# Two-layer language tower: attention values taken from the normalised tokens as split parts, the selector built elsewhere, the row gathers earlier

## The chip, the cores and the metric

One core of a Trainium2 chip runs the whole program in one launch. The metric is the device time of one execution in microseconds (us). TensorE (PE) multiplies matrices, VectorE (DVE), ScalarE (ACT) and GpSimd (POOL) work on elements, SyncE (SP) issues plain DMAs. Each engine takes its own instructions in order and waits on semaphores.

## The reference, cut to what matters

2048 token rows of 64 numbers are gathered from a table. Two layers follow: layer 0 has a Mamba block and a tree of small linear maps, layer 1 has causal attention with 8 heads and a mixture of 16 experts. What the change touches is the start and the attention. The kernel's program, in short:

```
h0 = table[rows]                                   # 2048 x 64
n0 = layernorm(h0);  h1 = h0 + n0                  # n0 goes through a second layernorm into the Mamba block
...
x  = layernorm(h1)                                 # the tokens that attention sees, 2048 x 64
for each head: q = x Wq + bq; k = x Wk + bk; v = x Wv + bv        # 64 wide each
    p = exp(q k' / 8 - rowmax), causal;  o = (p v) / sum(p)
h3 = h1 + concat(o) Wu + bu
```

## The kernel before

Tokens lie 128 to a tile, 16 tiles, in four chunks of 512. There is no planner: the order on each engine is the order in which the program is written, and semaphores with counts tie the engines together.

The opening. SyncE loads the ids and the Mamba weights. VectorE turns ids into row numbers (L1410 to L1420). GpSimd fills constants (L563 to L581), then issues sixteen gathers of 128 rows (L586), then builds the rest of the constants, `sel` last (L609, three selections over a 96x4096 bf16 table). `sel` serves as the selector that broadcasts rows in the Mamba block (L823) and in the experts. VectorE does two layernorms on each half of the tokens (`layernorm`, L1384 to L1406, called twice at L1437 to L1445), with a square root by ScalarE (L1150) in the middle of each. TensorE turns the halves (L744), ScalarE moves them on (L1182).

Layer 0's tree ends at about 396 us. Results go to memory and GpSimd gathers them back (L676), VectorE normalises each half (L1686 on), TensorE turns them into `xt`.

The attention. Heads go in pairs (`pair`), a head in four units (h, ic), ic being the chunk of 512 queries; unit ic has 4(ic+1) steps k, one for each tile of 128 keys, so a head has 40 steps. The last four steps of a unit lie on the diagonal and have 512, 384, 256 and 128 columns. A step is: `scores_turned` (L982, L983, in `F32R`, the rounded fp32 type of one pass), Exp on ScalarE (L1312) into one of four buffers `pt`, and three steps later `values` (L999), a plain fp32 matmul with `vh`, 65 columns wide (64 values and a column of ones for the denominator). Beside it TensorE computes the scores of the next unit for the row maxima (`scores_max`, L958), VectorE reduces them (L1714), and the maximum goes back through TensorE (`turn_max`, L970) into a row of q (L1728). Only then do the turned scores of the next unit begin. `project` (L1007) multiplies a unit's result with the head's Wu, and VectorE adds it to `h3` (L1737 to L1750).

The next head's q and k come by chunks in steps 4 and 8 of the units ic = 2 and 3 (`PREP`): TensorE `prep` (L942), ScalarE's two copies of high parts ahead of that step's Exp (L1292, L1293), VectorE's low parts (L1698, L1700), GpSimd's copies (L701, L703). The values of all heads are computed once ahead of the loops (L1019, 16 matmuls, copied by L1299), and GpSimd copies a head's part (L688).

Of the kernel before, what the change touches and what calls it, by code (L numbers as in the profile page):

```python
# [21 lines left out]
F32 = mybir.dt.float32  # L22
# [4 lines left out]
ALU = mybir.AluOpType  # L27
# [24 lines left out]
def tower_kernel(nc, a, out):  # L52
# [35 lines left out]
    with ExitStack() as ctx:  # L88
# [57 lines left out]
        sel = sb("sel", [96, 32, P], BF16)  # L146
        iota_e = sb("iota_e", [P, NE])
# [76 lines left out]
        s_const = sem("constants_ready")  # L224
        s_wm = sem("mamba_weights_loaded")
# [117 lines left out]
        wu = sb("wu", [E + 1, NH, E + 1])  # L343
        bub = sb("bub", [P, E])
        wh = sb("wh", [P, 2, 2, E])
        wuh = sb("wuh", [E + 1, 2, E + 1])
# [11 lines left out]
        vall = part("attention", [P, NT, NH * E])  # L358
        vh = part("attention", [P, 2, NT, E + 1])
# [6 lines left out]
        ot = sb("ot", [E + 1, BANK])  # L366
# [4 lines left out]
        s_vp = sem("v_projected")  # L371
        s_va = sem("v_in_sbuf")
        s_nir = sem("nident_r_ready")
        s_vh = sem("head_v_copied")
# [10 lines left out]
        s_ex = sem("exp_done")  # L385
        s_av = sem("av_step")
# [73 lines left out]
        VB = (3, 4, 6)  # L460
# [100 lines left out]
        def _(pool):  # L561
# [10 lines left out]
            st.did(pool.memset(wu[:, :, :], 0.0))  # L572
            st.after()

            st.did(pool.memset(wu[E:E + 1, :, E:E + 1], 1.0))
            st.after()
# [14 lines left out]
            pool.memset(zeros, 0.0).then_inc(s_zero, 1)  # L591
            st.did(pool.memset(onesb[:, :], 1.0))
# [14 lines left out]
            for part in range(3):  # L607
                st.after()
# [78 lines left out]
            def head_values(h, slot):  # L687
                pool.tensor_copy(vh[:, slot, :, 0:E], vall[:, :, h * E:(h + 1) * E]).then_inc(s_vh, 1)  # L688
# [1237 lines left out]
```

## Time and profile before

| what | value |
|---|---|
| runs | 1156.8, 1157.79, 1161.26 us, median 1157.79 |
| the profiled execution | 1158.22 us, of which its span is 1155.9 us |
| TensorE busy | 904.7 us, 3911 instructions |
| VectorE busy | 708.2 us |
| ScalarE busy | 499.8 us |
| GpSimd busy | 309.6 us |
| TensorE's granted clock, mean | 0.914 of 2.4 GHz |

Busy times overlap, and the share of an engine over the whole span says little where stages have different bounds; the stages have to be read one by one. A granted clock of 1.0 is 2.4 GHz, 0.5 is 1.2 GHz.

### The profile page before, as it was taken

The numbers are of one execution on the slowest core, as the hardware profiler recorded it, in microseconds if no ns is written. First come the engines' busy times: TensorE is split into PE (matmuls) and PEld (weight loads), VectorE is DVE, ScalarE is ACT, GpSimd is POOL, SyncE is SP. The second block draws the span as 40 slices with busy tenths as digits, with TensorE's granted clock in tenths as the row PEclk, the third lists the DMA queues.
The fourth block names the chain that finished last, engine by engine and source line by source line (L and its number), as shares of the span: only waits on it lengthen the run. The fifth ranks groups of instructions, "written<-read, shape, count | busy, mean of one in ns | idle before, by whom it ended". The sixth has DMA issues, their size and how long they took to land.

```text
span 1155.9 us, 13489 instructions
## 1 busy us (share of the span) xinstructions
PE 904.7 (78%) x3911; PEld 524.0 (45%) x3912; DVE 708.2 (61%) x1264; ACT 499.8 (43%) x895; POOL 309.6 (27%) x308
## 2 busy tenths in 40 slices
PE   0276888750599629999999999999999999548883
PEld 0122222230599614556555554555555555245552
DVE  4748999849556465637546363554627554358786
ACT  1246666632144215443434434344443433338673
POOL 7503666502766242010100001001000100105442
PEclk9986999965779759999999999999999999769997
DMA  2500000090100000000000000000000000000000
GB/s 21 123 0 1 0 1 1 1 158 15 61 11 14 16 16 1 1 1 2 1 0 0 0 0 0 0 0 0 0 0 1 1 1 1 0 1 1 0 0 18
DMA packets 32132, 13.47 MB, mean 12 GB/s; under 512 B 27154, under 2 KB 30359, under 8 KB 32090
## 3 DMA queue, kind: packets, MB, share of 16 engines
q1 hardware_dynamic: 30554, 11.29, 4.9%
q0 software_dynamic: 1536, 1.67, 1.0%
q8 instruction: 19, 0.31, 0.1%
q14 instruction: 23, 0.19, 0.1%
HBM read 9.52 MB, written 3.44 MB: 11 GB/s over the span
## 4 chain that ended last, share of the span: by engine, by line
PE 57%; POOL 13%; DVE 11%; issue 8%; ACT 8%; DMA 1%; POOLq 0%; ACTq 0%; DVEq 0%
PE ps L999 19%; POOL arena L621 7%; PE ps L958 6%; PE ps L982 6%; PE ps L983 5%; PE ps L914 5%; ACT late L1221 3%; PE ps L942 3%; PE ps L1007 2%; PE ps L895 2%; POOL qk L728 2%; POOL slots_x L650 1%; PE ps L1019 1%; POOL late L586 1%; POOL cen L676 1%
## 5 line engine op out<-in xcount | busy, mean ns | idle before, releaser
L1714 DVE TENSOR_REDUCE mx<-ps 128x1 f32<-128x512 f32 (+2 forms) x320 | 177.4, 604 | 111.2 <-PE ps L958 70.0
L982 PE MATMUL ps<-qk 128*128 128x512 f32 (+1 forms) x320 | 170.5, 533 | 8.6 <-ACT cen L1312 8.6
L999 PE MATMUL ps<-cen,arena 128*65 128x512 f32 (+1 forms) x320 | 154.2, 571 | 0.0
L958 PE MATMUL ps<-qk 128*128 128x512 f32 (+2 forms) x320 | 132.6, 472 | 8.8 <-DVE qk L1728 6.9
L999 PE MATMUL ps<-sq,arena 128*65 128x512 f32 (+2 forms) x320 | 125.5, 486 | 0.0
L1312 ACT ACTIVATE sq<-ps 128x512 f32<-128x512 f32 (+2 forms) x160 | 78.5, 490 | 107.1 <-PE ps L983 63.3
L1312 ACT ACTIVATE cen<-ps 128x512 f32<-128x512 f32 (+1 forms) x160 | 89.0, 575 | 77.6 <-PE ps L986 50.5
L701 POOL CAST qk<-qk 64x512 fp32r<-64x512 f32 x32 | 19.5, 610 | 372.7 <-ACT qk L1293 372.7
L983 PE MATMUL ps<-qk 128*128 128x512 f32 (+1 forms) x320 | 116.7, 365 | 0.0
L621 POOL TENSOR_TENSOR arena<-arena,late 128x512 f32<-128x512 f32 x64 | 81.0, 1267 | 99.2 <-DVE arena L1497 68.3
L814 PE MATMUL ps<-arena,ident 128*128 128x512 f32 x128 | 72.4, 648 | 21.8 <-POOL arena L621 21.7
L982 PEld LDWEIGHTS ps<-qk 128*128 128x128 f32 x320 | 61.7, 193 | 56.6 <-issue 30.5
L744 PE MATMUL ps<-ident,xn 128*64 128x128 f32 x64 | 14.9, 421 | 87.1 <-DVEq L1445 35.4
L958 PEld LDWEIGHTS ps<-qk 128*128 128x128 f32 x320 | 58.6, 189 | 50.1 <-issue 26.2
L1497 DVE TENSOR_TENSOR_SCAN arena<-ps,arena 128x512 f32<-128x512 f32 x64 | 80.7, 1262 | 0.0
L983 PEld LDWEIGHTS ps<-qk 128*128 128x128 f32 x320 | 60.8, 190 | 28.5 <-issue 25.6
L1698 DVE SCALAR_TENSOR_TENSOR qk<-ps,qk 64x512 fp32r<-64x512 f32 x32 | 21.9, 684 | 69.3 <-ACT qk L1293 68.9
L728 POOL TENSOR_TENSOR qk<-arena,qk 128x512 fp32r<-128x512 f32 x32 | 45.3, 1414 | 70.5 <-ACT qk L1347 66.1
L1221 ACT ACTIVATE late<-ps 128x512 f32<-128x512 f32 x64 | 38.2, 597 | 43.0 <-POOL arena L621 42.3
L663 POOL TENSOR_TENSOR arena<-arena 128x768 f32 (+1 forms) x32 | 48.6, 1542 | 25.2 <-PE ps L895 21.0
L1876 DVE TENSOR_TENSOR arena<-arena,ps 128x512 f32<-128x512 f32 x64 | 42.7, 681 | 18.0 <-ACT arena L1360 16.6
L1105 PE MATMUL ps<-qk 128*128 128x512 f32 x128 | 52.7, 497 | 0.8 <-POOL qk L728 0.8
(310 smaller groups left out, 1704.4 us busy)
## 6 DMA issues: line engine op xcount, KB each, us to landing
w2a_raw<-in_L_ffn_w2s SPq DMA_DIRECT2D x7, 512.0 KB, 8.2
w<-in_L_ffn_w SPq DMA_DIRECT2D x3, 512.0 KB
slots_x<-arena SPq DMA_DIRECT2D x4, 304.0 KB, 3.1
arena<-slots_x SPq DMA_DIRECT2D x1, 912.0 KB, 4.7
w2a_raw<-in_L_ffn_w2s SPq DMA_DIRECT2D x2, 256.0 KB, 5.9
slots_y<-sq SPq DMA_DIRECT2D x4, 128.0 KB, 2.4
slots_y<-xn SPq DMA_DIRECT2D x4, 128.0 KB, 2.4
out_h<-xn SPq DMA_DIRECT2D x1, 512.0 KB, 3.6
```

The costliest lines, as they stand in the source:

```text
L621: pool.tensor_tensor(hc[:, g % 4, :], hs[:, g % DS, :], c_sb[:, g % 2, :], ALU.mult).then_inc(s_hc, 1)
L728: pool.tensor_tensor(hp[:, 1, g % HR, :], hg[:, g % 4, :], hp[:, 0, g % HR, :].bitcast(F32), ALU.subtract).then_inc(s_hlp, 1)
L814: pe.matmul(ps[:, 6 + c % 2, :], ident[:, :], hc[:, g % 4, :], start=False, stop=(k == DS - 1))\
L914: m = pe.matmul(ps[:, 2 + k, tb * 2 * E:(tb + 1) * 2 * E], zr[:, (2 * k + t) % 4, q, b, :], w[:, bass.ds(o, 2 * E)], start=(q == 0), stop= ...
L958: m = pe.matmul(ps[:, g % 3, 0:w], q1[:, h, q0:q0 + P], k1[:, h, jc * BANK:jc * BANK + w], start=True, stop=jc < ic)
L982: pe.matmul(ps[:, bank, lo:BANK], k1[:, h, k * P:(k + 1) * P], q1[:, h, qs], start=True, stop=False)
L983: m = pe.matmul(ps[:, bank, lo:BANK], k2[:, h, k * P:(k + 1) * P], q2[:, h, qs], start=False, stop=k < 4 * ic)
L999: m = pe.matmul(ps[0:E + 1, 6, lo:BANK], vh[:, h, k, :], pt[g % 4][:, lo:BANK], start=(k == 0), stop=(k == 4 * ic + 3))
L1221: act.activation(c_sb[:, g % 2, :], ps[:, 2 + g % 2, :], ACT.Copy).then_inc(s_cc, 1)
L1312: act.activation(pt[g % 4][:, lo:BANK], ps[:, 3 + g % 2, lo:BANK], ACT.Exp).then_inc(s_ex, 1)
L1497: dve.tensor_tensor_scan(hs[:, k, :], ps[:, 4 + g % 2, :], dbu[:, g % 2, :], hs[:, k, BANK - 1:BANK] if c else 0.0, ALU.mult, ALU.add).the ...
L1714: dve.tensor_reduce(mx[:, n % 2, r, jc:jc + 1], ps[:, g % 3, 0:w], AX_X, ALU.max).then_inc(s_mxd, 1)
```

## The change

1. The value projection goes. The attention weights multiply the normalised tokens themselves, and Wv and Wu of a head are multiplied on the chip once (two rounds of eight small matmuls with a copy between). A token's row loses one column to the ones column; `vdrop` takes care of that.
2. The table `vx` (128 columns a tile: rounded high parts of 63 columns and the ones, then their low parts) is made once by GpSimd for all heads. `values` is two rounded passes of 128 columns, one with the high part of Exp (`phi`), one with the low part (`plo`).
3. ScalarE computes each Exp twice, rounded into `phi` and plain into `pt`; GpSimd subtracts them into `plo` (`exp_lo`), once a step. GpSimd's copies of the next head's q and k move into its step loop.
4. The row gathers move ahead of GpSimd's constants; fills of `wu` and `sel` go. `sel` is written by ScalarE from 96x32 entries that VectorE prepares.
5. The two layernorms of a half become one function, in which the second one's variance is worked out from the first one's.

```diff
             pool.sem_inc(s_wpad, 1)
-            for t in (identb, mask_q, mask_k, nident):
-                st.did(pool.memset(t[:, :], 0.0))
-            st.did(pool.memset(sel[:, :, :], 0.0))
-            st.did(pool.iota(iota_e[:, :], [[1, NE]], base=0, channel_multiplier=0,
-                             allow_small_or_imprecise_dtypes=True))
             pool.wait_ge(s_rows, 1)
...
             pool.memset(zeros, 0.0).then_inc(s_zero, 1)
+            for t in (identb, mask_q, mask_k, nident):
+                st.did(pool.memset(t[:, :], 0.0))
...
-            for part in range(3):
-                st.after()
-                st.did(pool.affine_select(out=sel[:, :, :], in_=sel[:, :, :], compare_op=ALU.not_equal,
-                                          fill=1.0, base=-32 * part, pattern=[[-1, 32], [0, P]],
-                                          channel_multiplier=1))
...
+            def exp_lo(g, lo):
+
+                if g:
+                    pool.wait_ge(s_pl, g)
+                pool.wait_ge(s_ex, g + 1 + SEED)
+                if g >= 4:
+                    pool.wait_ge(s_av, g - 3 + SEED)
+                pool.tensor_tensor(plo[:, g % 4, lo:BANK], pt[g % 4][:, lo:BANK], phi[:, g % 4, lo:BANK].bitcast(F32),
+                                   ALU.subtract).then_inc(s_pl, 1)
...
+            for h, tiles in enumerate(HALVES):
+                pool.wait_ge(s_xn, 4 + h)
+                xv, vv = xn[:, tiles, 0:E - 1], vx[:, tiles, :]
+                if h:
+                    pool.wait_ge(s_vh, h)
+                st.did(pool.tensor_copy(vv[:, :, 0:E - 1], xv))
+                st.after()
+                pool.tensor_tensor(vv[:, :, E:2 * E - 1], xv, vv[:, :, 0:E - 1].bitcast(F32), ALU.subtract).then_inc(s_vh, 1)
...
+                    for k in range(4 * (ic + 1)):
+                        if h + 1 < NH:
+                            if ic == 1 and k == 1:
+
+                                pool.wait_ge(s_pl, g)
+                                pool.wait_ge(s_hd, h * NCH + SEED)
+                                weights(h + 1, (h + 1) % 2)
+                            if k - 2 in PREP.get(ic, {}):
+                                pool.wait_ge(s_pl, g)
+                                copies(h + 1, (h + 1) % 2, PREP[ic][k - 2])
+                        exp_lo(g, max(0, k - 4 * ic) * P)
+                        g += 1
...
+            for h in range(NH):
+                m = pe.matmul(ps[0:E, 6, h * E:(h + 1) * E], wv[0:E + 1, h * E:(h + 1) * E], vdrop[:, :],
+                              start=True, stop=True)
+            m.then_inc(s_vw, 1)
+            pe.wait_ge(s_vwt, 1)
+            for h in range(NH):
+                m = pe.matmul(ps[0:E, 7, h * E:(h + 1) * E], ot[0:E, h * E:(h + 1) * E], wu[0:E, h, 0:E],
+                              start=True, stop=True)
+            m.then_inc(s_vw, 1)
...
                 pe.wait_ge(s_ex, p * NSTEP + g + 1 + SEED)
-                m = pe.matmul(ps[0:E + 1, 6, lo:BANK], vh[:, h, k, :], pt[g % 4][:, lo:BANK],
-                              start=(k == 0), stop=(k == 4 * ic + 3))
-                m.then_inc(s_av, 1)
+                pe.matmul(ps[:, 6, lo:BANK], vx[:, k, :], phi[:, g % 4, lo:BANK], start=(k == 0), stop=False)
+                pe.wait_ge(s_pl, p * NSTEP + g + 1)
+                pe.matmul(ps[:, 6, lo:BANK], vx[:, k, :], plo[:, g % 4, lo:BANK], start=False, stop=last)\
+                  .then_inc(s_av, 1)
...
-                for t in range(c * TPC, (c + 1) * TPC):
-                    if t >= 3:
-                        pe.wait_ge(s_va, t - 2)
-                    pe.matmul(ps[:, VB[t % 3], :], xt[:, t * P:(t + 1) * P], wv[:, :], start=True, stop=True)\
-                      .then_inc(s_vp, 1)
...
+            act.wait_ge(s_selm, 1)
+            act.activation(sel[:, :, :], selm[:, :].unsqueeze(2).to_broadcast([96, 32, P]), ACT.Copy).then_inc(s_sel, 1)
...
+                        act.activation(phi[:, g % 4, lo:BANK], ps[:, 3 + g % 2, lo:BANK], ACT.Exp)
                         act.activation(pt[g % 4][:, lo:BANK], ps[:, 3 + g % 2, lo:BANK], ACT.Exp).then_inc(s_ex, 1)
...
+            st.did(dve.tensor_scalar(vdrop[:, 0:E - 1], ident[0:E + 1, 0:E - 1], ident[0:E + 1, E - 1:E], None, ALU.subtract))
+            st.did(dve.tensor_copy(vdrop[:, E - 1:E], ident[0:E + 1, E:E + 1]))
```

The fused layernorm on VectorE, from its first square root on:

```
dve.wait_ge(s_std, 2 * h + 1)
st.did(dve.reciprocal(stat[:, 4, tiles], stat[:, 3, tiles]))
...
st.did(dve.tensor_tensor(stat[:, 5, tiles], stat[:, 4, tiles], stat[:, 4, tiles], ALU.mult))
...
st.did(dve.tensor_tensor(stat[:, 5, tiles], stat[:, 5, tiles], stat[:, 1, tiles], ALU.mult))
...
dve.tensor_scalar(stat[:, 2, tiles], stat[:, 5, tiles], EPS, None, ALU.add).then_inc(s_var, 1)
...
st.did(dve.tensor_tensor(sq[:, tiles, :], cen[:, tiles, :], wide(4), ALU.mult))
dve.wait_ge(s_std, 2 * h + 2)
st.did(dve.reciprocal(stat[:, 6, tiles], stat[:, 3, tiles]))
...
st.did(dve.tensor_tensor(xn[:, tiles, :], sq[:, tiles, :], wide(6), ALU.mult))
...
dve.sem_inc(s_xn, 1)
st.did(dve.tensor_tensor(h1[:, tiles, :], h0[:, tiles, :], sq[:, tiles, :], ALU.add))
```

## Rows read from the trace of the kernel before

**Rows 1.** Busy times in the attention loops; columns named in the first line.
```profile
core 0: us, PE busy (x) PEld busy (x) DVE busy (x) ACT busy (x) POOL busy (x), PEclk, DMA share, GB/s
...
452.60:1000.00 547.40, 526.14 (x2284) 295.02 (x2284) 284.26 (x601) 220.18 (x409) 44.68 (x78) 1.00 0.00 0
```

**Rows 2.** The same for the four units of one head, ic = 0 to 3.
```profile
520.00:528.20 8.20, 7.47 (x47) 4.88 (x46) 6.36 (x15) 2.94 (x6) 1.45 (x3) 1.00 0.01 2
528.20:541.50 13.30, 13.29 (x63) 7.91 (x64) 8.83 (x20) 4.14 (x8) 0.00 (x0) 1.00 0.00 1
541.50:563.20 21.70, 21.43 (x90) 11.93 (x89) 14.51 (x27) 9.27 (x17) 2.44 (x4) 1.00 0.00 1
563.20:588.10 24.90, 23.97 (x94) 12.40 (x93) 6.84 (x15) 11.66 (x21) 2.43 (x4) 1.00 0.00 1
```

**Rows 3.** Timeline of VectorE in the opening: start, us, instruction, [idle before].
```profile
4.31 0.17 DVE L1420 TENSOR_SCALAR rows<-idf 128x16 uint32<-128x16 f32 x1
...
32.31 0.69 DVE L1391 TENSOR_REDUCE stat<-late 128x8 f32<-128x512 f32 x1 [0.38 <-DMA late<-in_L_tok_ple_table,rows]
33.03 3.79 DVE L1393 TENSOR_SCALAR stat<-stat 128x8 f32<-128x8 f32 x1
...
37.58 4.20 DVE L1397 TENSOR_TENSOR sq<-cen 128x512 f32<-128x512 f32 x1
...
42.53 2.96 DVE L1401 TENSOR_SCALAR stat<-stat 128x8 f32<-128x8 f32 x1
...
51.23 0.69 DVE L1406 TENSOR_TENSOR xn<-cen,stat 128x512 f32<-128x512 f32 x1
```

**Rows 4.** Timeline of GpSimd in the opening.
```profile
9.69 1.13 POOL L586 DMA_INDIRECT late<-in_L_tok_ple_table,rows  x1 [0.93 <-POOL iota_e L581]
...
32.96 12.51 POOL L609 TENSOR_SCALAR_AFFINE_SELECT sel<-sel 96x4096 bf16<-96x4096 bf16 x3
```

**Rows 5.** ScalarE: its first square root; durations by shape (count, busy us, mean ns).
```profile
25.41 0.21 ACT L1150 ACTIVATE stat<-stat 128x8 f32<-128x8 f32 x1 [8.89 <-DVE stat L1401]
...
L1324 ACT ACTIVATE qk<-w 128x2048 fp32r<-128x2048 f32 x1 | 1.9, 1909 | 2.3 <-DVE late L1750 2.3
```

**Rows 6.** Timeline of VectorE where the tree's products begin.
```profile
316.73 1.02 DVE L1643 TENSOR_TENSOR zr<-ps,zr 128x384 fp32r<-128x384 f32 x2
```

**Rows 7.** Timeline, last chunk of the prologue, start of the loops; two Exps.
```profile
446.89 1.02 PE L942 MATMUL ps<-xt,wh 128*128 128x512 f32 x2
...
447.95 0.59 ACT L1292 ACTIVATE qk<-ps 64x512 fp32r<-64x512 f32 x1 [0.26 <-PE ps L942]
...
449.20 0.61 POOL L701 CAST qk<-qk 64x512 fp32r<-64x512 f32 x1 [3.01 <-ACT qk L1293]
...
449.88 0.61 POOL L703 CAST qk<-qk 64x512 fp32r<-64x512 f32 x1
...
452.64 0.56 PE L958 MATMUL ps<-qk 128*128 128x512 f32 x2 [1.06 <-DVE qk L1728]
...
453.90 0.60 ACT L1312 ACTIVATE cen<-ps 128x512 f32<-128x512 f32 x1 [1.92 <-PE ps L986]
...
482.74 1.09 ACT L1312 ACTIVATE cen<-ps 128x512 f32<-128x512 f32 x2
```

**Rows 8.** The chain's piece of one value product; GpSimd's durations by shape.
```profile
465.16 0.86 PE ps L999 x2
...
L621 POOL TENSOR_TENSOR arena<-arena,late 128x512 f32<-128x512 f32 x64 | 81.0, 1267 | 99.2 <-DVE arena L1497 68.3 <-ACT late L1221 30.9
...
L728 POOL TENSOR_TENSOR qk<-arena,qk 128x512 fp32r<-128x512 f32 x32 | 45.3, 1414 | 70.5 <-ACT qk L1347 66.1 <-PE ps L1105 4.4
...
L635 POOL TENSOR_TENSOR arena<-arena 128x16 f32<-128x16 f32 x1 | 0.2, 230 | 44.2 <-ACT arena L1240 44.2
```

**Rows 9.** Two lines of VectorE: duration in ns, minimum/median/maximum.
```profile
L1859 DVE TENSOR_TENSOR qk<-arena,qk x32: 676/1614/1744, 1043.0 to 1135.7; 128x512 fp32r<-128x512 f32 x32
...
L1750 DVE TENSOR_TENSOR late<-late,on x32: 424/424/426, 465.8 to 998.7; 128x256 f32<-128x256 f32 x32
```

More of the change, by code:

```diff
@@ L342, in tower_kernel @@
         wv = sb("wv", [P, NH * E])
[L343 removed]
+        wu = sb("wu", [P, NH, E + 1])
+        vdrop = sb("vdrop", [E + 1, E])
         bub = sb("bub", [P, E])
         wh = sb("wh", [P, 2, 2, E])
[L346 removed]
+        wuh = sb("wuh", [P, 2, E + 1])
         q1 = qk[:, 0]
@@ L705, in _ @@
             pool.wait_ge(s_wa, N_WA)
+            pool.wait_ge(s_vwu, 2)
             weights(0, 0)
-            copies(0, 0)
-            pool.wait_ge(s_va, NT)
-            pool.wait_ge(s_qc, 2 * NCH)
-            head_values(0, 0)
-            for h in range(1, NH):
-                pool.wait_ge(s_hd, (h - 1) * NCH + SEED)
-                weights(h, h % 2)
-                head_values(h, h % 2)
-                copies(h, h % 2)
+            for h, tiles in enumerate(HALVES):
[6 more added lines that the diff above has]
+                pool.tensor_tensor(vv[:, :, E:2 * E - 1], xv, vv[:, :, 0:E - 1].bitcast(F32), ALU.subtract).then_inc(s_vh, 1)
@@ new lines, in _ @@
+            pool.wait_ge(s_vh, 2)
+            for c in range(NCH):
+                copies(0, 0, c)
+            g = 0
+            for h in range(NH):
+                for ic in range(NCH):
+                    for k in range(4 * (ic + 1)):
[9 more added lines that the diff above has]
+                        g += 1
@@ L932, in _ @@
             blocks(TS // 2 - 1, 3, False)
+            pe.wait_ge(s_wa, N_WA)
+            pe.wait_ge(s_wpad, 1)
+            pe.wait_ge(s_vd, 1)
+            for h in range(NH):
[3 more added lines that the diff above has]
+            pe.wait_ge(s_vwt, 1)
+            for h in range(NH):
+                m = pe.matmul(ps[0:E, 7, h * E:(h + 1) * E], ot[0:E, h * E:(h + 1) * E], wu[0:E, h, 0:E],
+                              start=True, stop=True)
+            m.then_inc(s_vw, 1)
             turn_tokens(2)
             pe.wait_ge(s_xt, 3 * NCH)
-            pe.wait_ge(s_wa, N_WA)
             def prep(u, slot, c):
@@ L1280, in _ @@
             lo_products(TS // 2 - 1, 3, False)
+            act.wait_ge(s_vw, 1)
+            act.activation(ot[0:E, :], ps[0:E, 6, :], ACT.Copy).then_inc(s_vwt, 1)
+            act.wait_ge(s_vw, 2)
+            for k in range(2):
+                act.activation(wu[k * E:(k + 1) * E, :, 0:E], ps[0:E, 7, :].rearrange("p (h e) -> p h e", e=E), ACT.Copy)\
+                   .then_inc(s_vwu, 1)
             table(ACT.Sqrt, 2)
@@ L1296, in _ @@
                 hi_parts(c, 0, c)
-                for t in range(c * TPC, (c + 1) * TPC):
-                    act.wait_ge(s_vp, t + 1)
-                    act.activation(vall[:, t, :], ps[:, VB[t % 3], :], ACT.Copy).then_inc(s_va, 1)
             def pair(p, last):
@@ L1428, in _ @@
             dve.sem_inc(s_pad, 1)
+            dve.wait_ge(s_ident, 1)
+            st.did(dve.tensor_tensor(selm[:, :], ident[0:96, 0:32], ident[0:96, 32:64], ALU.add))
+            st.after()
+            dve.tensor_tensor(selm[:, :], selm[:, :], ident[0:96, 64:96], ALU.add).then_inc(s_selm, 1)
             dve.wait_ge(s_wm, N_WM)
```

95 lines of the change are left out of this document (58 added, 37 removed).

## Prediction

> **What bounds the kernel now.** I read the stages first (busy time of each engine in a stretch), then the timeline of the stretches that the change touches, then the durations by shape. In the stage of the attention loops, 452.6 to 1000 us, TensorE is busy 526 of 547 us at its full clock (granted share 1.00, so 2.4 GHz), VectorE 284, ScalarE 220 and GpSimd only 45 [rows 1]. One head takes four units (ic = 0 to 3), and they last 8.2, 13.3, 21.7 and 24.9 us, 68.1 together [rows 2]. So TensorE bounds the three long units. The short unit is bound by VectorE's row maxima of the next unit, which are eight reductions, and by what follows them. Ahead of the token matmuls the start of the program is one chain: row numbers, GpSimd's sixteen gathers, two layernorms on VectorE, by halves. In its second half three VectorE operations that work on SBUF alone, whose like take 0.2 to 0.7 us, take 3.79, 4.20 and 2.96 us [rows 3], just while GpSimd runs three selections over the 96x4096 table, 12.2 us in all [rows 4].
>
> **The opening.** The row numbers are ready at 4.48 us [rows 3], but the first gather starts at 9.69, behind memsets and an iota, with 0.93 us of its own idle time [rows 4]. With those behind the gathers it can start at 4.48 + 0.93 = 5.4, so 4.3 us are gained, and they arrive at VectorE whole, since its second half starts on a landing (32.31). The three selections leave GpSimd. What they cost VectorE is 3.79 + 4.20 + 2.96 less 0.17 + 0.70 + 0.17, which is 9.9 us. The second half lasts from 32.31 to 51.92, 19.6 us; without the 9.9 it is 9.7. The fused layernorm drops two wide reductions and two wide operations of 0.69 and moves the addition to h1 behind the signal, 3.5 us, and adds four small operations of some 0.2 with their gaps: 2.8 net. Together **-17.0 us**. The table is now written by ScalarE, 4096 elements in a row. The nearest row has 2048 in 1.909 us, so I take 3.7. ScalarE is idle for 8.9 us before its first square root at 25.41 [rows 5], that is from 16.5, and the root will come at about 21.0, so 0.8 us of cover is left; were it gone, 1 us would come back. Three small operations on VectorE (0.4 us) lie in front of a DMA wait. GpSimd's small fills now run beside the second half; each is 0.3 us or less but one, and I count 0 to 0.5.
>
> **Value weights and split.** Sixteen small matmuls and three copies of 0.6 us go to TensorE and ScalarE behind the tree's last block (about 396 us), where both wait some 20 us for GpSimd's second series of gathers: nothing. `vdrop` is two VectorE operations in front of the first low part of z at 316.73, which follows its releaser at once [rows 6], beside GpSimd's products: 0.4 us if they are free, 3 if each waits for one product of GpSimd, and 0.85 us of idle time behind the first z to take some of it. I take **+1.2**. Three extra fills on VectorE before the attention gate only the first half of tokens, and the second is what sets the end: nothing. GpSimd's split of the tokens ends about 2 us behind the second half and is needed 4 us later.
>
> **Prologue of the attention.** The 16 value projections go. But each of the four chunks is already a ring: TensorE's projection, two copies on ScalarE, two low parts on VectorE, then the next projection, 4.3 us, with the value matmuls almost hidden in it. Behind the last low part, which ends beside GpSimd's last copy at 450.5, 2.1 us more pass until the first score matmul of the loop at 452.64 [rows 7]. That tail falls to about a copy and its waits. Against it the clock may stay at its low level in sparser work, which makes each projection 1 us longer. Bounds 0 and 3.5 gained; I take **-2**.
>
> **The attention loops.** A value product in plain fp32 takes 0.86 us [rows 8], which is four times 512 columns at 2.4 GHz (0.85). In the rounded type of the scores a pass takes the columns once, and there are now two: 0.43 us less a full step, 116 us over the 320 steps. It does not come free. ScalarE writes Exp twice: two in a row take 1.09 us [rows 7]. And GpSimd subtracts one from the other, 128x512, once a step. The like operation takes 1.267 us in 64 cases [rows 8]. From 0.23 us at 16 columns to 1.267 at 512 it is 0.196 + 0.00209 a column: 1.00, 0.73 and 0.46 at 384, 256 and 128. Between an operation and the next that waits for it GpSimd leaves 0.07 us (449.20 + 0.61 to 449.88) [rows 7]. A head has 28 full steps and 4 of each shorter kind: 35.5 + 8.8 + 40 x 0.07 = 47.1 us. Eight copies of 0.61 with gaps add 5.4, the head's weights 0.6. That is 53 us of GpSimd where there were 6, and TensorE falls to some 51. So **GpSimd is the new bound**, and what counts is where it must stand still:
>
> - At each unit's end. Values of the last step wait for its low part, the next scores come behind them in TensorE's order, 1.26 us from the first score matmul to the first Exp (452.64 to 453.90), 1.09 for the two Exps, and 0.15 of waits and a last short pass: 2.5 us.
> - At the preparation of the next head's chunk at k = 4. ScalarE's Exp of step 4 stands behind its copies of the projection, which TensorE issues behind the values of step 1, which now wait for GpSimd. From the end of GpSimd's step 1: 0.27 for the pass, 1.06 from projection to copy, 1.2 for the copies, 1.09 for the Exps, 3.7 us, in which GpSimd has steps 2 and 3, 2.7 us. So 1.0 us is lost, in ic = 2 and ic = 3. At k = 8 its own copies (1.4 us) fill the wait.
> - Where VectorE takes the shared port: in each unit two operations of some 0.15 us and one of 0.42 [rows 9] stand against GpSimd, 0.7 us if each lies between two of GpSimd's.
>
> The units: ic = 1: 2.5 + 9.1 + 0.6 + 0.7 = 12.9. ic = 2: 2.5 + 14.4 + 2.7 + 1.0 + 0.7 = 21.3. ic = 3: 2.5 + 19.8 + 2.7 + 1.0 + 0.7 = 26.7. ic = 0 stays VectorE's: 8.2 plus 0.7 of waiting for GpSimd's port behind the maxima, 8.9. The head is 69.8, against 68.1: +1.7 in each of seven heads, and about +0.5 in the last, where preparation and copies fall away on both sides: **+12.5**. Bounds: without port conflicts and with 0.4 less at each end 65.5 a head, -21 in all; with each full subtraction at 1.41 us, the mean that the low parts of the experts have on GpSimd beside VectorE, 28 x 0.15 more, +46.
>
> A low part on the other engine would be shorter: VectorE does 128x512 in 0.676 us where it is undisturbed, and in 1.614 at the median beside GpSimd [rows 9]. The Trainium skill (GPSIMD Engine Reference, "4.1 Engine selection") sends elementwise work to VectorE as about twice as fast with two inputs. It speaks against where this subtraction was put; the sum above already has GpSimd's own duration from the rows.
>
> **Sum.** The profiled execution took 1158.2 us, 2.3 more than its span and 0.4 more than the median. 1158.2 - 17.0 + 1.2 - 2 + 12.5 = 1152.9; against the median 1152.5. A difference under 0.5% (5.8 us) can't be told from none here.
>
> **Rivals.**
> 1. *GpSimd bounds, but its pauses overlap.* ScalarE runs up to four steps ahead, so ends and preparation cost less than I add, or maxima and ports don't meet. Head 65.5 to 68: attention -20 to 0, time 1121 to 1140. For it: VectorE is only half busy. Against it: all values of a unit stand before the next unit's scores in TensorE's order.
> 2. *The port decides (slower).* Each of VectorE's three operations waits for a whole subtraction, up to 1.3 us, and the second one anew; the row maximum comes late, TensorE stands at the turning of the maxima with values queued behind it. In ic = 1 and 2 I find about 1 us of slack for that, so from 1 us on it is paid. At 2 us more in each of 32 units, or at 1.41 us a subtraction, it is 30 to 60 us more than no conflict: 1170 to 1190. For it: the low parts of the experts, 1.614 against 0.676.
>
> The Trainium skill (SBUF — State Buffer, "SBUF: two separate sides") has the port shared by VectorE and GpSimd as an exclusive lock, held for a whole instruction, and counts an operation of VectorE against it if it has two SBUF inputs or runs in a two-port mode. The three stretched operations of the opening agree. By that rule the 320 maxima, which read PSUM, never wait and three operations a unit do, which is this rival and no more; were it a sharing of bandwidth, the maxima would stretch too.
>
> 3. *TensorE's saving arrives.* GpSimd follows at less than TensorE's pace and the head falls to TensorE's 53 to 55 us: about 1030. Against it are 53 us of GpSimd's work alone, with no pause.
> 4. *The opening gives little*, since something else holds the first token matmuls: 1165 to 1170. Against it: the landing and the stretched operations are in the chain itself.
>
> **How the numbers follow.** Chances: my case, 1144 to 1163 in its own range, 0.45; rival 1: 0.27; rival 2: 0.20; rival 3: 0.03; rival 4: 0.05. The range 1124 to 1180 leaves out rival 3, the far end of rival 2 and a little of rival 1, less than 2 in 10. Faster by over 0.5% (below 1152.0): rivals 1 and 3 and about a third of my case, 0.46. Slower (above 1163.6): rival 2, most of rival 4 and the edge of mine, 0.26. Within: 0.28.
>
> **What would show it.** The second half's transposes start at about 35 us, not 52; no small operation of VectorE lasts 3 us there. In the loops GpSimd is busy some 430 us, with subtractions of 1.27 us 1.34 apart, TensorE's busy share falls to about 0.75, a head takes 66 to 72 us. Its idle time lies at unit ends, some 2.5 us, released by ScalarE's Exp, and about 1 us at k = 4. I am wrong if the subtraction isn't 1.27 us, if the Exps don't come at 0.55 us each, or if TensorE waits more for the row maximum than for GpSimd.

## The result and the profile after

The changed kernel takes 1168.01 us at the median of four runs (1166.05 to 1171.17), the kernel before 1157.3 beside it (1156.8 to 1161.26): ratio 1.0088, 95% interval 1.0053 to 1.0122. It is slower by 10 us, or 0.9%, where a gain of 5 us was forecast. The profiled execution of the changed kernel is the longest of the four, 1171.17 us with a span of 1169.4. That is 13.5 us over the span before, so the differences below are some 3 us larger in all than those of the medians.

The time moved in three places. The table gives the same points of the program in both traces (us from the start of the span).

| point | before | after | difference | the stretch alone |
|---|---|---|---|---|
| second half of the first tokens normalised | 51.92 | 33.59 | -18.3 | -18.3 |
| normalised tokens ahead of the attention | 427.06 | 408.49 | -18.6 | -0.2 |
| first score matmul of the loops | 452.64 | 433.41 | -19.2 | -0.7 |
| last head added | 999.16 | 1008.64 | +9.5 | +28.7 |
| end of the span | 1155.9 | 1169.4 | +13.5 | +4.0 |

The opening, first on GpSimd and then on VectorE: start, duration, instruction, [idle before it], as in [rows 3, 4].
```profile
4.64 1.13 POOL L586 DMA_INDIRECT late<-in_L_tok_ple_table,rows  x1 [1.05 <-DVE rows L1453]
...
27.61 0.69 DVE L1480 TENSOR_REDUCE stat<-late 128x8 f32<-128x512 f32 x1 [3.10 <-DMA late<-in_L_tok_ple_table,rows]
28.33 0.17 DVE L1482 TENSOR_SCALAR stat<-stat 128x8 f32<-128x8 f32 x1
...
32.90 0.69 DVE L1506 TENSOR_TENSOR xn<-sq,stat 128x512 f32<-128x512 f32 x1
```
The second half starts 4.7 us earlier on its landing and lasts 6.0 us, not 19.6. The scaling that took 3.79 us takes 0.17.

The attention loops whole (the columns of [rows 1]), then the eight units of the second pair of heads, each cut 0.3 us ahead of the copy of a unit's outputs (L1348):
```profile
433.40:1008.60 575.20, 494.70 (x2284) 342.04 (x2284) 311.51 (x600) 346.59 (x728) 395.73 (x390) 0.94 0.00 1
...
577.50:588.40 10.90, 9.80 (x45) 7.40 (x45) 5.98 (x14) 3.66 (x9) 3.47 (x4) 0.69 0.01 2
588.40:601.80 13.40, 12.10 (x66) 8.74 (x65) 10.21 (x21) 7.82 (x17) 9.18 (x10) 1.00 0.00 0
601.80:624.30 22.50, 19.00 (x89) 13.15 (x89) 15.87 (x27) 14.12 (x29) 16.18 (x16) 1.00 0.00 0
624.30:651.20 26.90, 21.45 (x93) 13.60 (x93) 7.85 (x15) 18.12 (x37) 21.36 (x20) 1.00 0.00 0
651.20:658.70 7.50, 6.64 (x44) 5.09 (x45) 6.05 (x14) 3.58 (x9) 3.49 (x4) 1.00 0.00 1
658.70:672.70 14.00, 13.08 (x67) 9.78 (x65) 10.25 (x21) 7.96 (x17) 9.09 (x10) 0.88 0.00 0
672.70:695.40 22.70, 19.30 (x89) 13.56 (x89) 15.86 (x27) 14.12 (x29) 16.18 (x16) 0.98 0.00 0
695.40:724.30 28.90, 23.69 (x92) 15.32 (x92) 7.70 (x15) 18.33 (x37) 21.20 (x20) 0.90 0.00 0
```
Two things are to be seen. GpSimd, 45 us busy before, now works 396, and in the longest unit 21.4 of 26.9 us. And TensorE, at its full clock all through before [rows 1, 2], is granted 0.94 of it: 0.69 in the first unit of a pair, 0.90 in the last, so it is for a part of them at 1.2 GHz. From copy to copy a pair took 138.3 us before (9.1, 14.4, 21.7, 24.9 and 7.1, 14.3, 21.7, 24.9) and takes 146.8.

GpSimd alone in the longest unit of a pair's first head: the x2 are two subtractions behind one another.
```profile
626.68 2.64 POOL L702 TENSOR_TENSOR plo<-cen,phi 128x512 fp32r<-128x512 f32 x2 [2.51 <-ACT cen L1345]
629.39 2.72 POOL L702 TENSOR_TENSOR plo<-sq,phi 128x512 fp32r<-128x512 f32 x2
633.76 2.66 POOL L702 TENSOR_TENSOR plo<-cen,phi 128x512 fp32r<-128x512 f32 x2 [1.65 <-ACT cen L1345]
636.49 0.60 POOL L690 CAST qk<-qk 64x512 fp32r<-64x512 f32 x1
637.15 0.61 POOL L692 CAST qk<-qk 64x512 fp32r<-64x512 f32 x1
637.84 2.62 POOL L702 TENSOR_TENSOR plo<-sq,phi 128x512 fp32r<-128x512 f32 x2
```
From here to the end of the unit it has no gap over 0.1 us. This is what a bounding engine looks like: packed, with two pauses, one at the unit's start (2.51) and one ahead of step 4 (1.65). In the unit before it the second pause is 2.07 us. Its chain reads backwards from GpSimd's start at 611.99, over all engines:
```profile
605.49 1.00 PE L1038 MATMUL ps<-wuh,ot 128*128 128x65 f32 x8
...
607.27 2.65 POOL L702 TENSOR_TENSOR plo<-sq,phi 128x512 fp32r<-128x512 f32 x2
...
608.26 0.39 PE L1031 MATMUL ps<-plo,vx 128*128 128x512 f32 x1
...
608.49 1.02 PE L973 MATMUL ps<-xt,wh 128*128 128x512 f32 x2
...
609.54 0.59 ACT L1327 ACTIVATE qk<-ps 64x512 fp32r<-64x512 f32 x1 [1.41 <-PE ps L973]
...
610.15 0.60 ACT L1328 ACTIVATE qk<-ps 64x512 fp32r<-64x512 f32 x1
...
610.77 0.60 ACT L1344 ACTIVATE phi<-ps 128x512 fp32r<-128x512 f32 x1
...
611.26 0.59 ACT L1345 ACTIVATE cen<-ps 128x512 f32<-128x512 f32 x1
...
611.99 1.30 POOL L702 TENSOR_TENSOR plo<-cen,phi 128x512 fp32r<-128x512 f32 x1 [2.07 <-ACT cen L1345]
```
Step 1's subtraction had ended at 607.19. Its pass of the values (L1031) came only at 608.26, since TensorE had first to do the projection of the outputs (L1038, 1.00 us) and two further steps of its queue, and it did them without a gap. The next head's projection (L973), ScalarE's two copies and two exponentials follow one by one.

### The profile page after: what moved, and what is told of

Its sections match the earlier page's. It is cut to its first block and busy times, and to the rows that moved or that the text cites. A ratio compares the mean times of both kernels' runs of the same rounds, so it can differ in the third digit from the quotient of the medians.

```text
span 1169.4 us, 14466 instructions
## 1 busy us (share of the span) xinstructions
PE 864.0 (74%) x3911; PEld 566.8 (48%) x3912; DVE 727.5 (62%) x1266; ACT 623.2 (53%) x1203; POOL 649.1 (56%) x618
## 5 line engine op out<-in xcount | busy, mean ns | idle before, releaser
L702 POOL TENSOR_TENSOR plo<-cen,phi 128x512 fp32r<-128x512 f32 (+1 forms) x160 | 197.0, 1231 | 154.6 <-ACT cen L1345 116.1
L1344 ACT ACTIVATE phi<-ps 128x512 fp32r<-128x512 f32 (+1 forms) x320 | 172.8, 540 | 105.2 <-PE ps L1017 59.0
L702 POOL TENSOR_TENSOR plo<-sq,phi 128x512 fp32r<-128x512 f32 (+2 forms) x160 | 161.5, 1009 | 18.6 <-ACT sq L1345 5.6
L1013 PE MATMUL ps<-qk 128*128 128x512 f32 (+1 forms) x320 | 143.6, 449 | 25.5 <-ACT cen L1345 25.5
L1031 PE MATMUL ps<-plo,vx 128*128 128x512 f32 (+1 forms) x320 | 131.3, 412 | 39.8 <-POOL plo L702 36.0
L989 PE MATMUL ps<-qk 128*128 128x512 f32 (+2 forms) x320 | 121.2, 441 | 12.9 <-DVE qk L1803 9.0
L1029 PE MATMUL ps<-phi,vx 128*128 128x512 f32 (+1 forms) x320 | 126.8, 396 | 0.0
L1014 PE MATMUL ps<-qk 128*128 128x512 f32 (+1 forms) x320 | 122.4, 382 | 0.0
L1031 PEld LDWEIGHTS ps<-plo,vx 128*128 128x128 f32 x320 | 61.5, 192 | 80.5 <-POOL plo L702 73.9
L1013 PEld LDWEIGHTS ps<-qk 128*128 128x128 f32 x320 | 65.7, 205 | 48.4 <-ACT cen L1345 38.8
L832 PE MATMUL ps<-arena,ident 128*128 128x512 f32 x128 | 71.3, 639 | 22.2 <-POOL arena L620 22.0
L989 PEld LDWEIGHTS ps<-qk 128*128 128x128 f32 x320 | 65.0, 214 | 37.9 <-issue 13.6
L1014 PEld LDWEIGHTS ps<-qk 128*128 128x128 f32 x320 | 64.8, 202 | 8.4 <-issue 3.4
L662 POOL TENSOR_TENSOR arena<-arena 128x768 f32 (+1 forms) x32 | 51.6, 1635 | 26.6 <-PE ps L913 22.4
L1029 PEld LDWEIGHTS ps<-phi,vx 128*128 128x128 f32 x320 | 63.2, 197 | 5.6
L1348 ACT ACTIVATE ot<-ps 128x512 f32<-128x512 f32 x32 | 19.1, 598 | 84.3 <-PE ps L1031 84.3
```

What stands on the lines that cost most here:

```text
L702: pool.tensor_tensor(plo[:, g % 4, lo:BANK], pt[g % 4][:, lo:BANK], phi[:, g % 4, lo:BANK].bitcast(F32), ALU.subtract).then_inc(s_pl, 1)
L989: m = pe.matmul(ps[:, g % 3, 0:w], q1[:, h, q0:q0 + P], k1[:, h, jc * BANK:jc * BANK + w], start=True, stop=jc < ic)
L1013: pe.matmul(ps[:, bank, lo:BANK], k1[:, h, k * P:(k + 1) * P], q1[:, h, qs], start=True, stop=False)
L1014: m = pe.matmul(ps[:, bank, lo:BANK], k2[:, h, k * P:(k + 1) * P], q2[:, h, qs], start=False, stop=k < 4 * ic)
L1029: pe.matmul(ps[:, 6, lo:BANK], vx[:, k, :], phi[:, g % 4, lo:BANK], start=(k == 0), stop=False)
L1031: pe.matmul(ps[:, 6, lo:BANK], vx[:, k, :], plo[:, g % 4, lo:BANK], start=False, stop=last)\
```

## The experiments

Each kernel ran beside the kernel before on one chip. That one's median was 1159.18 us beside the opening alone, the moved projection copies, the zero matmuls and the quarter; 1159.98 beside the selector matrix and the three shared subtractions; 1159.25 beside the last two.

### The opening alone

The kernel before, with the gathers first, the selector matrix by ScalarE and the two layer norms fused; its attention is untouched.

> The kernel before with the opening's part of the change alone: the gathers first, the selector matrix by VectorE and ScalarE, the two layer norms fused; attention as before. Theory (the opening gave 18.3 us at the end of half 2 and kept them up to the first loop score, attention took 28.7 back): 1139 us, 18 below before. Rival 'the opening gives little of its own, the checkpoints moved for another reason': 1150 to 1157. Rival 'the loss in attention follows the earlier start (something late there takes it back)': 1157.

Measured: 1142.89 us (five runs), ratio 0.9866 (0.984 to 0.9891), 4 us above the 1139 expected. The loops, and the line that adds a head:
```profile
433.00:980.70 547.70, 526.30 (x2287) 294.95 (x2284) 284.49 (x601) 220.22 (x409) 45.21 (x78) 1.00 0.00 0
...
L1785 DVE TENSOR_TENSOR late<-late,on x32: 424/426/428, 447.0 to 980.3; 128x256 f32<-128x256 f32 x32
```
The last head is added 18.4 us earlier than before (the line starts at 980.3, against 998.7 in [rows 9]) and the loops are the old ones. So the opening keeps its whole gain to the end of the attention, and the loss of the full change is all in the attention's part: 1168.0 less 1142.9, 25 us. The span is only 14.4 us shorter, since the experts' stage behind the loops took 160.8 us and not 156.7. It took 160.8 in the full change too. Its code is the same in all three. What differs is the clock, in stretches of 4 us from the same point of the program, the kernel before first:
```profile
1035.16:1039.16 4.00, 3.22 (x27) 2.85 (x25) 2.72 (x4) 2.34 (x4) 0.00 (x0) 0.82 0.00 0
```
and this kernel:
```profile
1016.70:1020.70 4.00, 4.00 (x27) 3.65 (x24) 2.06 (x3) 1.76 (x3) 0.00 (x0) 0.50 0.00 0
...
1028.70:1032.70 4.00, 4.00 (x11) 2.38 (x10) 1.35 (x3) 1.93 (x5) 1.60 (x1) 0.65 0.00 0
```
Before, TensorE's clock rose within the first of these stretches; here it stays at 1.2 GHz through it, and falls for a moment 12 us later. Nothing in the change aims at that. I read these 4 us as where the rise happens to fall, but that is not shown: in the traces of all eleven other kernels the stage took 158.0 to 161.4 us, never the 156.7 of the kernel before, and the medians of this kernel too give only 16.3 of the 18.4 us.

The Trainium skill (TensorE: Matmul & The Clock Gate, "Part 1: The HAM clock gate") says that the number of matmuls at the low clock varies between runs of one kernel. The traces here are of different kernels, so they agree with that without showing it.

### The selector matrix back on GpSimd

The edit in short:

```
             for t in (mask_k ...): affine_select
+            memset(sel); 3 x affine_select(sel)       # on GpSimd, behind the gathers
-            act.activation(sel, selm.unsqueeze(2)...)
```

> The changed kernel with the selector matrix back on GpSimd (a memset and three selections of about 12.5 us each in the kernel before), but behind the gathers as now. Theory (the gathers' place gives the gathers' share, the selections taken from GpSimd give the stretched VectorE operations' share): the gathers' rows land as in after, half 2 ends later than 33.6 us by as much as VectorE's operations stretch beside the selections; 4 to 12 us more than after, 1172 to 1180. Rival 'only the gathers' place counts': within 2 us of after, 1166 to 1170. Rival 'GpSimd's constants now end late and the first scan waits for them': more than 15 us over after.

Measured: 1182.22 us, ratio 1.0192 (1.0177 to 1.0206), which is 12 us over the full change by the two ratios. (The 12.5 us of the expectation are those of the three selections together [rows 4].) VectorE's second half beside the selections:
```profile
28.02 0.69 DVE L1483 TENSOR_REDUCE stat<-late 128x8 f32<-128x512 f32 x1 [3.30 <-DMA late<-in_L_tok_ple_table,rows]
28.74 3.31 DVE L1485 TENSOR_SCALAR stat<-stat 128x8 f32<-128x8 f32 x1
...
32.81 4.20 DVE L1489 TENSOR_TENSOR sq<-cen 128x512 f32<-128x512 f32 x1
...
37.77 2.96 DVE L1493 TENSOR_SCALAR stat<-stat 128x8 f32<-128x8 f32 x1
...
41.44 3.25 DVE L1499 TENSOR_TENSOR stat<-stat 128x8 f32<-128x8 f32 x1
...
45.84 0.69 DVE L1509 TENSOR_TENSOR xn<-sq,stat 128x512 f32<-128x512 f32 x1
```
Four operations that take 0.17, 0.69, 0.17 and 0.17 us in the full change last until a memset of 3.5 us and three selections of 4.07 us on GpSimd are done: 12.5 us in all. The half ends at 46.53, 12.9 us behind the full change. So of the opening's 18.3 us GpSimd's work on the table holds 12.9, and the place of the gathers and the fused norms hold the other 5.4 together. This split belongs to this order of GpSimd's work: 3.1 of the 12.9 come from the memset, which in the kernel before stood ahead of the gathers and held those. The rival that only the place counts falls.

### ScalarE's projection copies behind the exponentials

```
+    act.activation(phi..., Exp); act.activation(pt..., Exp)
     if k in PREP[ic]: hi_parts(...)          # copies of the next head's projection
-    act.activation(phi..., Exp); act.activation(pt..., Exp)
```

> The changed kernel with ScalarE's two copies of the next head's projection behind the two exponentials of the same step instead of ahead of them. Theory (GpSimd's subtraction sets the pace, and its pause of 1.7 to 2.2 us in steps 4 of two units a head is an exponential queued behind copies that wait for TensorE): 13 of the 14 pauses shrink to 0.5 us or less, 15 to 20 us less than after, 1148 to 1153. Rival 'the pauses are swallowed by what follows, TensorE and its clock set the pace': within 4 us of after, 1164 to 1172.

Measured: 1145.35 us, ratio 0.9903 (0.9868 to 0.9939). One moved line takes off 22.7 us by the medians, 21 by the ratios, and the whole change is then faster than the kernel before. The same step of the same unit as above:
```profile
600.82 1.36 POOL L702 TENSOR_TENSOR plo<-cen,phi 128x512 fp32r<-128x512 f32 x1
...
602.80 1.30 POOL L702 TENSOR_TENSOR plo<-cen,phi 128x512 fp32r<-128x512 f32 x1 [0.63 <-POOL plo L702]
```
The pause of 2.07 us is gone, and 0.63 is left one step later. Over the fourteen units with a preparation these pauses fall from 27.6 us (step 4) to 8.6 (step 5). The pair from copy to copy is 10.8, 13.4, 20.8, 26.6 and 8.6, 13.3, 20.8, 25.5: 139.9 us against 146.8. The three-block units give 1.7 and 1.8. The longest unit of the first head gives only 0.3, since its pause at the start grew from 2.51 to 3.17 while the other fell from 1.65 to 0.70. Its clock is at 0.94 now, where it was at 1.00. The longest of the second head, where the clock had been at 0.90 and is now at 1.00, gives 3.4, and the one-block unit ahead of it takes 1.0 back. The expected 0.5 us or less a pause was too hopeful, and the time came out below what was expected all the same.

### Zero matmuls to hold the clock

```
     pe.matmul(values, phi part)
+    if k >= 4 * ic: 2 or 3 x pe.matmul(ps[:, 6, :], zeros, q1[:, h, 0:512], start=False)
     pe.wait_ge(s_pl, ...)
```

> The changed kernel with matmuls of zero weights added to TensorE's queue, two or three of 512 columns ahead of each wait for the subtraction's result in the last four steps of a unit, so that TensorE does not stand there; they add zero to the values. Theory (the clock falls to 1.2 GHz because TensorE stands in the units' tails, and that costs 2 to 4 us at the pair's boundary and in the last unit): granted clock 0.99 or more in the attention loops, pairs 3 to 5 us shorter, less 0.5 us a unit for the added work: 1150 to 1166. Rival 'the clock costs nothing since GpSimd sets the pace and TensorE has slack': 1168 to 1176 with the clock at 0.99.

Measured: 1184.07 us, ratio 1.0212 (1.018 to 1.0244).
```profile
433.00:1023.30 590.30, 537.75 (x2636) 390.80 (x2636) 310.83 (x601) 345.44 (x728) 396.86 (x390) 0.98 0.00 1
```
The clock is at 0.98, and the time is 16 us longer. TensorE's waits for the subtraction fell (19 us, 34 times, from 36 us, 58 times), but the 352 extra matmuls, 107 us, stand ahead of the last passes of each unit. Neither the expected 1150 to 1166 nor the rival's 1168 to 1176 came, and the run is inconclusive on what the clock costs: this filler, placed where the next instruction is due, cost more than it gave. The last experiment does it better.

### A quarter of the subtraction

GpSimd subtracts 128 columns of each tile. The low parts of the others stay zero (a memset ahead of the loops, not shown here, sets them), and this part of the computation is left out.

```
-    pool.tensor_tensor(plo[:, g % 4, lo:BANK], pt[...][:, lo:BANK], phi[..., lo:BANK], subtract)
+    pool.tensor_tensor(plo[:, g % 4, lo:lo + P], pt[...][:, lo:lo + P], phi[..., lo:lo + P], subtract)
```

> The changed kernel with GpSimd's subtraction on 128 columns of each exponential tile instead of on all 128 to 512; the low parts of the other columns are left at zero, so that part of the computation is left out. TensorE's, ScalarE's and VectorE's instructions are unchanged. Theory (GpSimd's subtraction is the bound of the loops): GpSimd's busy time falls from 396 to about 190 us, the loops fall from 575 us to TensorE's 495 to 530, total 1115 to 1130. Rival 'the subtraction is not the bound, the waits for copies, projections and ScalarE are': 1155 or more. Rival 'the second exponential makes ScalarE the bound': ScalarE's busy share of the loops rises over 0.8 and the total stays over 1140.

Measured: 1096.44 us, ratio 0.9461 (0.9433 to 0.9489).
```profile
433.00:934.30 501.30, 445.79 (x2284) 322.90 (x2284) 284.16 (x601) 343.29 (x728) 184.16 (x390) 0.99 0.00 1
```
With every instruction in place and only GpSimd's 212 us less, the loops lose 74 us. The time is below the 1115 to 1130 expected. The clock comes back to 0.99 by itself, and ScalarE with the same 343 us isn't in the way. The subtraction is the bound, and the low clock is its consequence. TensorE is still busy 445.8 us, 55.7 a head, where the forecast had some 51; why its saving is smaller was not taken apart.

### The subtraction shared with VectorE

Three kernels. The first gives VectorE the last four subtractions of every unit but the one-block ones. The second adds ScalarE's moved copies. The third gives VectorE those of the one-block units too.

```
+    dve.tensor_tensor(plo[:, g % 4, lo:BANK], pt[...], phi[...], subtract).then_inc(s_pd, 1)   # k >= 4 * ic
```

> The changed kernel with the subtraction of the last four steps of each unit with more than one block (widths 512, 384, 256 and 128) on VectorE; GpSimd keeps the full-width ones ahead of them and those of the one-block units. Theory (GpSimd's subtraction bounds the loops, the last one is what TensorE waits for at a unit's end): each of the 24 units is 2 to 3 us shorter, the pause in step 4 stays: 50 to 70 us less than after, 1100 to 1120. Rival 'VectorE's share makes VectorE the bound or its maxima late' (its busy share of the loops was 0.54): 1140 or more. Rival 'the lock of a shared port': VectorE's subtraction of 512 columns takes over 1.2 us beside GpSimd.

> The split of the subtraction between VectorE and GpSimd together with ScalarE's projection copies behind the exponentials. Theory: the two pauses are of different places and add up in part; the pace of TensorE (501 us in the run with 128 columns subtracted) is the floor: loops 501 to 520, total 1095 to 1115. Rival 'they are the same slack': within 5 us of the split alone.

> As the run before it, with the four steps of the one-block units on VectorE too. Theory: the unit at the pair's boundary falls from 10.9 to 9 us and the other one-block unit stays at 7.1 to 7.5: 6 to 10 us less than the run before it. Rival 'VectorE's eight maxima and the sum of the head already fill that unit': the same or 2 to 6 us more.

Measured: 1173.04 (ratio 1.0093, 1.0064 to 1.0121), 1150.85 (0.9928, 0.9913 to 0.9942) and 1173.87 us (1.0116, 1.0102 to 1.0131). The expected 50 to 70 us didn't come; the first is as slow as the full change. The second run's trace shows two reasons. The first stands in the eight four-block units, where both engines subtract at once:
```profile
563.21 2.54 DVE L1858 TENSOR_TENSOR plo<-cen,phi 128x512 fp32r<-128x512 f32 x2 [3.37 <-ACT cen L1353]
...
563.75 3.13 POOL L710 TENSOR_TENSOR plo<-sq,phi 128x512 fp32r<-128x512 f32 x2
```
VectorE's 512 and 384 columns take 0.68 [rows 9] and 0.56 us where it is undisturbed, 1.24 together. Here they take 2.54, and GpSimd's two take 3.13 and not 2.65. So they don't run side by side, and the rival of the shared port holds here.

The second reason stands in the sixteen two- and three-block units. There VectorE subtracts undisturbed, but late, behind the low parts of the next head (L1784, L1786) and the row maximum (L1814) in its own queue, and TensorE waits:
```profile
539.70 0.69 DVE L1786 TENSOR_TENSOR qk<-ps,qk 64x512 fp32r<-64x512 f32 x1
540.32 0.68 DVE L1858 TENSOR_TENSOR plo<-cen,phi 128x512 fp32r<-128x512 f32 x1
...
541.05 0.50 PE L1042 MATMUL ps<-plo,vx 128*128 128x512 f32 x1 [1.08 <-DVE plo L1858]
...
542.54 0.56 DVE L1858 TENSOR_TENSOR plo<-cen,phi 128x384 fp32r<-128x384 f32 x1
...
543.15 0.69 PE L1042 MATMUL ps<-plo,vx 128*128 128x384 f32 x1 [1.14 <-DVE plo L1858]
```
TensorE waits 25.8 us for VectorE's subtractions (L1042), 23 times, all in such units, and 21.0 for GpSimd's, where it waited 39.4 for GpSimd's in the run with the moved copies alone. How much of the missing gain each reason holds was not separated. The moved copies give 22.2 us on top of the split, as they gave 22.7 without it. With them alone the time was 5.5 us shorter by the medians, 3 by the ratios, whose intervals overlap: the split gains nothing in either company. That the third is 23 us slower than the second was not taken apart; TensorE's waits for VectorE's subtractions rise in it from 25.8 to 42.3 us.

The Trainium skill (SBUF — State Buffer, "SBUF: two separate sides") has the port shared by VectorE and GpSimd as a lock, held for the whole instruction, that an operation of VectorE with two SBUF inputs must take against one of GpSimd that reads there. The stretched pairs agree with it.

### The copies of the scores' halves on ScalarE

On top of the moved copies: the eight copies a head that double `k1` and `q2` leave GpSimd for ScalarE, one step behind.

```
-    pool: copies(h + 1, ...) at k - 2 in PREP[ic]
+    act:  activation(k1[E:P] <- k1[0:E], Copy); activation(q2[0:E] <- q1[0:E], Copy) at k - 1 in PREP[ic]
```

> The run with ScalarE's projection copies behind the exponentials, and also the eight copies a head that double the scores' halves (k1 and q2, 0.61 us each on GpSimd) moved to ScalarE, one step behind. GpSimd is left with nothing but subtractions in the wide units. Theory (GpSimd sets the pace of the two- and three-quarter units, so 1.2 us taken from it is 1.2 us gained, 2.4 us in each of those units): 14 such units, 20 to 34 us less, 1111 to 1125. Rival 'ScalarE, with 350 of 550 us busy and two copies more behind an exponential, makes the next exponential late': the pause in step 5 takes the gain back, within 5 us of 1145. Rival 'the units' starts and ends set the pace, not GpSimd's sum': 1138 to 1148.

Measured: 1129.69 us (six runs), ratio 0.9749 (0.9718 to 0.978), 15.7 us under the run that moved the copies only (18 by the ratios). GpSimd in the longest unit, steps 4 to 7:
```profile
618.35 1.29 POOL L702 TENSOR_TENSOR plo<-cen,phi 128x512 fp32r<-128x512 f32 x1
619.88 1.29 POOL L702 TENSOR_TENSOR plo<-cen,phi 128x512 fp32r<-128x512 f32 x1 [0.24 <-ACT cen L1339]
622.16 2.65 POOL L702 TENSOR_TENSOR plo<-sq,phi 128x512 fp32r<-128x512 f32 x2 [0.98 <-ACT sq L1339]
```
The unit fell from 26.6 to 25.0 us where 2.7 us of GpSimd's work left it. The rest came back as pauses released by ScalarE, 0.24 and 0.98 us at the first preparation and 0.44 and 0.98 at the second: theory and first rival are each half right.

### Holding the clock at the pair's boundary

On top of that: matmuls without effect into the projection's bank, five in the last steps of a pair and three while TensorE waits for the last copy.

```
+    if n == NU - 1 and not last and k >= nt - 2: pe.matmul(ps[:, 5, :], nident_r, q1[:, h, 0:512])
...
+    3 x pe.matmul(ps[:, 5, :], nident_r, q1[:, h, 0:512])     # before project(p, NU - 1)
```

> The run before it, with matmuls of no effect (512 columns, into the bank of the projection, which nobody reads then) on TensorE in the last five steps of a pair and three more while it waits for the last copy of the outputs. Theory (TensorE's clock falls there and the first one-block unit of the next pair pays 1.5 to 2 us): three boundaries, 3 to 6 us less than the run before it, and that unit at 9 us and not 10.8. Rival 'the clock costs nothing there, the unit is long since every engine starts empty': the same within 2 us or up to 3 us more, with the clock up.

Measured: 1129.14 us (six runs), ratio 0.9738 (0.9713 to 0.9763). The first unit of the second pair, without the filler:
```profile
566.28:577.19 10.91, 9.72 (x44) 7.27 (x44) 6.30 (x15) 3.66 (x10) 3.47 (x4) 0.69 0.01 2
```
and with it:
```profile
565.01:573.91 8.90, 7.92 (x47) 5.34 (x46) 6.14 (x15) 3.66 (x9) 3.48 (x4) 1.00 0.01 2
```
The same unit with the same work falls from 10.9 to 8.9 us when the clock stays up: 2.0 us is what the low clock costs there. Without the filler the three boundaries were 10.9, 9.5 and 10.6 in the profiled run, with it 8.9 each or less. The medians don't separate the two kernels. The gain is visible in the unit and lies below what the whole program's time can tell. Both beat the kernel before by 2.5 or 2.6%, and the full change by 39 and 41 us by the ratios.

## Why the prediction was wrong

**Opening, forecast -17.0, measured -18.3.** Right in mechanism and size: the landing 4.7 us earlier (4.3 forecast), the second half 6.0 us long (6.9 forecast), the stretched operations gone, and 12.9 us back when the table went back to GpSimd. The 0.8 us of cover for ScalarE's table were not there: VectorE waited 0.81 us for the first root and not 0.28, but in the first half, which doesn't set the end.

**Value weights and split, forecast +1.2, measured -0.2.** The cost was smaller and came from another place. `vdrop`'s first operation took 1.45 us beside GpSimd (L1707), but nothing of it arrives: at the first half's addition ahead of the attention the difference is -19.4. Then 0.8 us is lost in the second half, whose addition is stretched beside GpSimd's split of the first half, a cost that the forecast did not have; the kernel before first:
```profile
421.87 0.69 DVE L1686 TENSOR_TENSOR h<-h,cen 128x512 f32<-128x512 f32 x1 [3.52 <-DMA cen<-slots_y,rows]
...
402.46 1.52 DVE L1761 TENSOR_TENSOR h<-h,cen 128x512 f32<-128x512 f32 x1 [3.58 <-DMA cen<-slots_y,rows]
```

**Prologue, forecast -2, measured -0.7.** Inside its bounds of 0 and 3.5, and for the reason named: at 1.2 GHz the projections of this stretch took 1.12 us at the median and up to 1.22, where before they took 0.59 at the median.

**Attention, forecast +12.5, measured +28.7. This step failed.** The bound was named rightly, and the durations were right: 1.29 us a full subtraction (1.27 forecast), 395.7 us of GpSimd (some 430 forecast). Its pauses were too small, and so was its price of TensorE's queue and clock. By units of the second pair, after less before, against the forecast differences of +0.7, -0.4, -0.4 and +1.8 a head:

| unit | first head | second head |
|---|---|---|
| one block | +1.7 | +0.4 |
| two blocks | -1.0 | -0.3 |
| three blocks | +0.8 | +0.9 |
| four blocks | +1.9 | +4.0 |

That is +8.5 a pair where +3.4 was forecast. Over all eight heads the one-block units are 11.4 us longer, the two-block units 7.1 shorter, the three-block units 4.1 longer and the four-block units 20.3 longer, which is the 28.7.

- *"So 1.0 us is lost, in ic = 2 and ic = 3."* It was 2.07, 1.65 and 2.18 in single units, and 27.6 us in the fourteen units together, where the sum had 14: this is the term that was mis-sized. The sum started the chain at the end of GpSimd's step 1, but TensorE reached that pass 1.07 us later, behind the projection of the outputs (1.00 us at step 3, L1038) and its own queue. The links behind were costed rightly. Moving ScalarE's copies took 22.7 us off the program, more than the whole loss against the kernel before: the order of that one line decides the sign.
- *TensorE's clock.* The attention term has TensorE at full clock throughout, and the low clock only in the prologue. Once TensorE waits for GpSimd, it is granted 0.94. The boundary unit pays 2.0 us for it, shown by the filler, 5.8 us over the three boundaries. The very first unit is 1.9 us longer than before, and the clock is at 0.5 for its first 5.1 us. The longest unit of the second head is 28.95, 28.95 and 28.0 us in three pairs against 26.9 in the first head, 5.2 us in all; in the second pair 0.90 was granted, with pauses of 3.20, 1.22 and 2.18 us. This one is argued from the trace and not shown by an experiment, and the granted share alone doesn't decide it: the longest unit of the third pair's first head has nearly the same share and takes 27.0 us, since its low stretch lies at its end and not at its start. Its row, its low end, and the low start of the unit with 28.95:
```profile
771.30:798.30 27.00, 22.90 (x93) 15.04 (x93) 7.85 (x15) 18.13 (x37) 21.35 (x20) 0.91 0.00 0
793.50:798.30 4.80, 4.80 (x16) 3.32 (x14) 0.00 (x0) 1.10 (x4) 4.16 (x5) 0.50 0.00 0
...
695.40:701.30 5.90, 5.90 (x21) 4.33 (x21) 2.12 (x5) 3.85 (x7) 2.77 (x3) 0.50 0.00 0
```
In the low start stand the first scores and the projection of the outputs (1.6 us and not 1.0), on which the exponentials of steps 0 to 3 wait.
- *The port, 0.7 us a unit.* In the loops two operations of VectorE a unit were stretched at the median, the addition from 0.42 to 0.73 us and a small cast of the row maximum (L1794) from 0.17 to 0.82, but GpSimd's timeline has no gap for them. TensorE's waits for VectorE rose only from 8.8 to 14.1 us. So the cost is a wait on VectorE, mostly with slack, and nothing on the bound. The maxima that read PSUM take 0.68 us at 512 columns as before. This term was too large and hid a part of the miss.

These terms overlap (a pause at a low clock is also longer) and are not a full account of the 16.2 us between forecast and measurement. Other signs that the forecast gave: a pair takes 146.8 us, so a head 73.4 and not 66 to 72, and TensorE's busy share is 0.86 and not 0.75.

**The rivals.** The first (pauses overlap) and the third (TensorE's saving arrives) are refuted for this kernel; the run with a quarter of the subtraction shows how much was behind it, 74 us, and even that run (1096) is far from the third's 1030. The second, slower by the port, gave nearly the right time by the wrong mechanism: in the full change it isn't the port. The fourth falls by the opening alone. Of the 13.5 us between the two spans, 4 lie in the experts' stage, which no step of the forecast had; they go with a later rise of the clock.

## What to carry to other kernels

When an engine becomes the bound, cost each chain that ends at it from where the other engines' queues really stand and not from where the data is ready: two copies in front of an exponential were worth 22.7 us here. Ask also what the old bound does once it waits, since TensorE's clock fell with the pauses here and made the next chain longer (10.9 us and not 8.9). Before you move work off the new bound, ask whether the other engine shares a port with it and where the work will stand in that engine's queue: copies moved to ScalarE gained 15.7 us, subtractions moved to VectorE, stretched in some units and late in the others, gained nothing.

## What the runs showed of the hardware

- Two-input operations of VectorE on SBUF operands and GpSimd's subtractions slow each other: 2.54 us for two of VectorE's that start beside GpSimd, and 3.13 us for two of GpSimd's, against 1.24 and 2.65 apart. VectorE's reductions that read PSUM did not stretch in the same loops (0.68 us before and after).
- Small operations of VectorE (0.17 us) last 2.96 to 3.31 us beside GpSimd's memset and selections over a 96x4096 table.
- The one-block unit at a pair's boundary takes 10.9 us at a granted clock of 0.69 and 8.9 at 1.00, with the same work; eight matmuls that nobody reads, around TensorE's last wait of the pair, make the difference.
- A four-block unit of the full change took 28.95 us with TensorE at 1.2 GHz for its first 6 us, 27.0 with it there for its last 5, and 26.9 at full clock throughout.
- The same experts' stage took from 156.7 to 161.4 us in the twelve kernels, whose code is the same there. In the three traces read for it (before, after, the opening alone) it went with where TensorE's clock rose.
